# Two norms between attention and a scan: a shorter chain of small VectorE instructions, and two statistics exchanged

**Trace summary.** The page is one execution under the profiler, slowest core; times in us unless marked ns, Lnnn a source line. Parts: engine busy times, 40 slices in busy tenths (PEclk is TensorE's granted clock), DMA queues, the critical chain, the costliest instruction groups (busy, mean ns, idle before and its releaser), DMA issues.

```text
span 128.1 us, 4775 instructions; the slowest of 8 cores (127.1 to 128.1 us)
## 1 busy us (share of the span) xinstructions
PE 119.6 (93%) x2033; PEld 82.0 (64%) x1862; DVE 93.9 (73%) x403; ACT 89.8 (70%) x168; POOL 44.9 (35%) x84
## 2 busy tenths in 40 slices
PE   2999898999999999699889999999999999999991
PEld 0334453775867859597357777777777777777760
DVE  5888888377998989828676767677766666677662
ACT  4007897899999769973079697795959689595500
POOL 6931969307803156743051013130211313031200
PEclk9999999999999999999999999999999999999999
DMA  3999502211121111100000001001010100101101
GB/s 110 209 271 328 201 26 60 73 36 31 36 56 35 42 50 37 46 0 5 0 0 8 0 0 47 0 5 42 5 42 5 45 3 5 42 5 42 47 0 42
DMA packets 5545, 6.53 MB, mean 51 GB/s; under 512 B 1138, under 2 KB 3892, under 8 KB 5524
## 3 DMA queue, kind: packets, MB, share of 16 engines
q1 hardware_dynamic: 5332, 6.04, 16.2%
q0 software_dynamic: 192, 0.20, 0.6%
HBM read 3.57 MB, written 1.08 MB: 36 GB/s over the span
## 4 chain that ended last, share of the span: by engine, by line
PE 76%; DVE 6%; DMA 5%; ACT 5%; issue 3%; POOL 2%; SPq 1%; DVEq 0%; POOLq 0%; ACTq 0%
PE ps_qk L1056 8%; PE ps_t L1293 7%; PE ps_s L1293 7%; PE ps_s L1026 6%; DMA qq<-qkl 5%; PE ps_v L1014 4%; PE ps_o L1293 4%; PE ps_qk L1293 4%; PE ps_x L1293 4%; PE ps_v L1293 4%; PE ps_o L1014 3%; PE ps_t L1123 2%; POOL qkl L390 2%; PE ps_s L1240 2%; PE ps_t L1110 2%
## 5 line engine op out<-in xcount | busy, mean ns | idle before, releaser
L390 POOL TENSOR_TENSOR qkl<-qk,qq 128x512 f16<-128x512 f32 x8 | 9.4, 1172 | 15.8 <-DVE qq L874 8.0
L1026 PE MATMUL ps_s<-blank 128*128 128x512 f16 x31 | 10.1, 491 | 2.3 <-DVE blank L740 2.3
L1326 PEld LDWEIGHTS <-wsh 128*128 128x128 f16 x127 | 12.2, 96 | 0.0
L1318 PEld LDWEIGHTS <-wsh 128*128 128x128 f16 x127 | 12.1, 96 | 0.0
L891 DVE TENSOR_REDUCE nmax<-ps_s 128x8 bf16<-128x1024 f32 x8 | 9.8, 1219 | 2.3 <-PE ps_s L1082 2.3
L460 POOL TENSOR_TENSOR xrl<-xr,xrh 128x128 f16<-128x128 f32 x7 | 2.9, 419 | 24.1 <-ACT xr L617 24.1
L617 ACT ACTIVATE xlh<-xo,affine 64x128 f16<-64x128 f32 x15 | 9.1, 605 | 1.5 <-DVE affine L735 1.2
L617 ACT ACTIVATE xl<-xo,affine 64x128 f32<-64x128 f32 x14 | 8.5, 605 | 0.2
L557 ACT ACTIVATE gst<-gst,eps 128x1 f32<-128x1 f32 x2 | 0.6, 294 | 11.3 <-DVE gst L711 11.3
L647 ACT ACTIVATE res<-xo,wtb 64x128 f32<-64x128 f32 x16 | 8.2, 515 | 0.3
L1026 PEld LDWEIGHTS ps_s<-blank 128*128 128x128 f16 x31 | 3.7, 125 | 7.5 <-issue 3.8
(11 more groups left out here) (343 smaller groups left out, 511.2 us busy)
## 6 DMA issues: line engine op xcount, KB each, us to landing
raw<-x_taps SPq DMA_DIRECT2D x8, 256.0 KB, 7.9
out<-og SPq DMA_DIRECT2D x8, 132.0 KB, 1.7
xo<-x_rows SPq DMA_DIRECT2D x3, 256.0 KB, 3.0
kk<-kk SPq DMA_DIRECT2D x16, 32.0 KB, 1.9
qq<-qkl SPq DMA_DIRECT2D x16, 32.0 KB, 1.9
kl<-qkl SPq DMA_DIRECT2D x10, 32.0 KB, 1.9
wtb<-w_conv SPq DMA_DIRECT2D x1, 289.0 KB, 6.6
xo<-x_rows SPq DMA_DIRECT2D x2, 128.0 KB, 5.2
```

The lines of the kernel that those rows point to most:

```text
L390: nc.gpsimd.tensor_tensor(qkl[s][:], qk[s % 2][:], qq[s][:], ALU.subtract).then_inc(qkl_done, 1)
L1026: nc.tensor.matmul(to, blank[:, 0:P], blank[:], start=True, stop=True)
L1318: nc.tensor.ldweights(wsh[:, 0, :])
L1326: nc.tensor.ldweights(wsh[:, 0, :])
```

**Timings so far.**

| | before |
|---|---|
| time, median of 3 runs | 130.19 us (129.96 to 134.06) |
| the profiled execution's own time | 129.88 us |
| its span, slowest core | 128.1 us (cores 127.1 to 128.1) |
| TensorE busy | 119.6 us, 93% |
| VectorE busy | 93.9 us, 73% |
| ScalarE busy | 89.8 us, 70% |
| GpSimd busy | 44.9 us, 35% |
| chain that ended last, by engine | TensorE 76%, VectorE 6%, DMA 5%, ScalarE 5%, issue 3%, GpSimd 2% |

**Task.**

```python
x = x + attention_of_conv(gn(x))      # 3x3 convs, dilation 2, to q, k, v; attention along each row of 128
x = x + column_scan(gn(x))            # from the last column to the first

def gn(v):                            # one mean and variance for each of 32 channels, over 64x128 pixels
    return (v - m) / sqrt(var + 1e-5)

def step(h, xcol):                    # 128 columns, one after the other
    g = relu(conv5(xcol + h) + b)
    return g, g
```

**Change tried.** In the refinement, with r the root, v the reciprocal and b the base, before computes `over = b*v`, `square = r*r*v`, `step = (square - 3)*r` and `affine = over*step`. After computes `square = r*r*v`, `over = b*v*r` and `affine = (square - 3)*over`, where `square` is read as a broadcast operand of a `scalar_tensor_tensor`. `over` moves from `gathered` to `corrected`, behind the wait for the root, in both norms; `gst` is one column narrower. At the end of attention the statistics of group 7 are issued before those of group 6.

```diff
@@ -710,29 +710,29 @@
                 dve.wait_ge(gn_rows, which + 1)
                 nc.vector.bn_aggr(gst[:, 0:2], ps_x[:, 0:R * parts[which].shape[2]]).then_inc(agg_ok, 1)
                 dve.wait_ge(agg_ok, which + 1)
-                inverse = gst[:, 4:5]
                 nc.vector.tensor_scalar(gst[:, 2:3], gst[:, 1:2], EPS, None, ALU.add).then_inc(eps_added, 1)
                 if which == 0:
                     nc.vector.tensor_scalar(base[0][:, 1:4], signs[:], gst[:, 0:1], -0.5 * X_SCALE, ALU.mult, ALU.mult).then_inc(base_ok, 1)
                 else:
                     nc.vector.tensor_scalar(base[1][:, 1:2], gst[:, 0:1], 0.5, None, ALU.mult).then_inc(base_ok, 1)
                 dve.wait_ge(eps_added, which + 1)
-                nc.vector.reciprocal(inverse, gst[:, 2:3]).then_inc(inverse_ok, 1)
+                nc.vector.reciprocal(gst[:, 4:5], gst[:, 2:3]).then_inc(inverse_ok, 1)
                 if which == 0:
                     weights_max()
+
+
+            def corrected(which, done):
+
+                root, inverse, square = (gst[:, i:i + 1] for i in range(3, 6))
+                dve.wait_ge(inverse_ok, which + 1)
+                dve.wait_ge(std_ok, which + 1)
+                nc.vector.tensor_scalar(square, root, root, inverse, ALU.mult, ALU.mult).then_inc(square_ok, 1)
                 dve.wait_ge(base_ok, 3 + which)
-                dve.wait_ge(inverse_ok, which + 1)
-                nc.vector.tensor_scalar(over[which][:], base[which][:], inverse, None, ALU.mult).then_inc(over_ok, 1)
-
-
-            def corrected(which, done):
-
-                root, inverse, square, step = (gst[:, i:i + 1] for i in range(3, 7))
-                dve.wait_ge(std_ok, which + 1)
-                link(nc.vector.tensor_scalar(square, root, root, inverse, ALU.mult, ALU.mult))
-                link(nc.vector.tensor_scalar(step, square, 3.0, root, ALU.subtract, ALU.mult))
+                nc.vector.tensor_scalar(over[which][:], base[which][:], inverse, root, ALU.mult, ALU.mult).then_inc(over_ok, 1)
+                dve.wait_ge(square_ok, which + 1)
                 dve.wait_ge(over_ok, which + 1)
-                nc.vector.tensor_scalar(affine[which][:], over[which][:], step, None, ALU.mult).then_inc(done, 1)
+                nc.vector.scalar_tensor_tensor(affine[which][:], square.to_broadcast(over[which].shape), 3.0, over[which][:],
+                                               ALU.subtract, ALU.mult).then_inc(done, 1)
 
             nc.vector.memset(eps[:], EPS).then_inc(eps_ok, 1)
             for s in range(4):
@@ -953,9 +953,9 @@
                 cols = xo[:, (2 * NG - 2 + t) * W:(2 * NG - 1 + t) * W]
                 last = nc.vector.scalar_tensor_tensor(cols, frm, unscale_v[:], cols, ALU.mult, ALU.add)
                 last.then_inc(resid if t else resid_first, 1)
-            stats2(NG - 2)
             dve.wait_ge(resid_first, 1)
             stats2(NG - 1)
+            stats2(NG - 2)
 
             dve.wait_ge(bn2, NG)
             last_parts(1, bst[:, NG - 3:NG, :])
```

More of the change, by code:

```diff
@@ L154, in build @@
         first = sb("first", [P, 2])
-        gst = sb("gst", [P, 7])
+        gst = sb("gst", [P, 6])
         gr_hi = sb("gr_hi", [P, 2, COLS + 2], F16)
@@ L241, in build @@
         chain = sem("chain"); bn1 = sem("bn1")
-        gn_in = sem("gn_in"); gn_rows = sem("gn_rows"); std_ok = sem("std_ok"); agg_ok = sem("agg_ok"); own_ok = sem("own_ok"); base_ok = sem("base_ok"); eps_added = sem("eps_added"); inverse_ok = sem("inverse_ok"); over_ok = sem("over_ok"); inner_ok = sem("inner_ok"); gn1_ok = sem("gn1_ok"); gn2_ok = sem("gn2_ok")
+        gn_in = sem("gn_in"); gn_rows = sem("gn_rows"); std_ok = sem("std_ok"); agg_ok = sem("agg_ok"); own_ok = sem("own_ok"); base_ok = sem("base_ok"); eps_added = sem("eps_added"); inverse_ok = sem("inverse_ok"); square_ok = sem("square_ok"); over_ok = sem("over_ok"); inner_ok = sem("inner_ok"); gn1_ok = sem("gn1_ok"); gn2_ok = sem("gn2_ok")
         xn_done = sem("xn_done"); xn1_ok = sem("xn1_ok"); hi0_rest = sem("hi0_rest"); hi_done = sem("hi_done"); lo_done = sem("lo_done")
```

**Forecast.** Where the change acts, a latency chain between the two layers, not an engine's throughput, was taken to bound the kernel. Savings of 0.19 + 0.25 + 0 = 0.44 us took 130.19 to 129.7 us, between 129.3 and 130.2 in 8 of 10 cases.

**Effect.** The kernel now needs 0.91% more time.

Over 23 runs each the kernel after took 131.80 us (median, 130.44 to 135.66) and the kernel before 130.29 us (129.69 to 134.42). The ratio is 1.0091 with a 95% interval of 1.0066 to 1.0116: the change costs about 1.2 us. The ratio goes by the runs that are within 1.5% of the fastest and have no half of the chip at a lower clock, which are 18 of the 23 of the kernel after.

A forecast was written before the change was run, and what follows sets the result against it.

The forecast's parts named there:

- The statistics in the other order: End of attention: group 7's statistic goes first while GpSimd adds group 6; both end near 61.61, not 61.80, 0.19 us less.
- One dependent start less: Second norm's root tail: product and scaled base are independent, so one of three dependent starts is dropped, priced at 0.25 us.
- The first norm's 0.25 us: First norm: the same saving is worth 0, as the first normalised columns wait for ScalarE, in a table load to 12.04.
- The strongest way to be slower: Earlier statistic stretches GpSimd's add while the shifted first norm disturbs attention's transfers: gain eaten, some 0.4 us added, 130.6.

**Why the prediction was wrong.**

The prediction forecast 129.7 us, 0.44 us less than before, and 131.80 us was measured against 130.29. Point by point:

- **The statistics in the other order save 0.19 us.** Right. From GpSimd's add on group 6 to the norm's aggregate it is 2.19 us and was 2.38.
- **One dependent start less saves 0.25 us at the second norm.** Right, with a size of 0.22: the first columns follow 1.83 us after the aggregate's start, and did 2.05 us. With these two parts of the change alone, a typical core ended 0.4 us earlier (127.1 against 127.5 us, median of all core spans), but the kernel took 1.0002 (0.9972 to 1.0032) of before. The metric is the slowest of eight cores, and in the profile of this kernel and in that of the kernel before the slowest core loses 1.0 and 1.1 us to a late transfer at the last group. The prediction took a core's gain for the kernel's; whether these delays alone ate the gain is not shown.
- **The first norm's 0.25 us is worth nothing, as ScalarE is in its table load and "only GpSimd starts a little earlier".** This is the step that failed. With the first norm changed alone the kernel took 131.62 us, a ratio of 1.0128 (1.0053 to 1.0202). ScalarE indeed gained nothing. But with GpSimd and VectorE both starting earlier, VectorE's split of the weights into high and low halves lasts 0.74 instead of 0.48 us, and behind it a 16 KB packet of instructions that had started behind the first move of K between partitions (19.01 us on core 0, the move's last packet at 18.88) starts ahead of its end (18.79). The prediction priced the result's earlier coming by the engines that wait for it, and not by the transfers behind them.
- **The strongest way to be slower** was put at the attention stage's transfers, disturbed by the shifted first norm, which was the right place; but its size of 0.4 us was too small (1.2 us measured), and at 130.6 us it lay outside the stated range. Its other half, that the earlier statistic stretches GpSimd's add, did not come (0.73 us, before 0.72).

The main cause of the loss is that packet. On seven of the eight cores of the profile the move of K lands late (on core 0 after 3.6 us instead of 1.9), and group 0's first row maximum comes 11.4 to 11.7 us after the first norm's aggregate instead of 9.9. Of these 1.5 to 1.8 us, 0.7 to 1.3 are left at the second norm's aggregate, the gain of 0.19 already counted, and the typical core of the kernel after ends at 128.3 us, that of the kernel before at 127.5 (medians of the core spans). The rest of the kernel's loss goes with TensorE's clock. Where its idle time of 1.7 to 2.0 us, spent waiting for K, is followed by a fall of the granted clock to 0.50, as on five cores of a profiled execution with the first norm changed alone, some 1.5 us more are lost. Of the 18 runs of the kernel after that the ratio goes by, the three in which no core has a mean clock of 0.983 or less took 130.4 to 130.8 us, the others 131.3 to 132.2. The one core where the move got through lost nothing and ended 0.5 us ahead of before.

That it is the packet and not the norm shows in the kernel before with a single blank matmul of 64 columns added at an idle place of TensorE: 131.85 us, a ratio of 1.0134 (1.0070 to 1.0198), with the packet ahead of the move's end and the first row maximum at 11.77 us on the core that was hit. It also shows in the changed kernel with one blank matmul less, on a core whose weight split still took 0.74 us: there the packet came behind the move, and the first row maximum at 9.96 us. And in the changed kernel one wait, which lets GpSimd start behind VectorE's weight split, brought the packet back behind the move on all profiled cores and the time to 130.12 us (0.998 of before, 0.9943 to 1.0018).

What stays open is the link between the two: why the kernels with a weight split held up by 0.26 us mostly have an instruction packet that starts some 0.2 us earlier against the K move. The held-up split does not fix it, as the one core shows that had it and no loss. It is not the length of VectorE's program (two instructions added at its end: 131.51 us), and not the earlier result of the norm (a dummy instruction that restored the old timing: 131.73 us). The trace has no record of when a packet is asked for. Which of GpSimd and VectorE is the stretched one goes with starts 0.09 instead of 0.08 us apart, which was seen and not tested. Open is also why the clock falls on some cores and not on others after a wait of the same length.

**What to carry to other kernels.**

A gain off the critical path is not free of effect: ask which transfer or which engine's start it moves, and by how much that one clears its neighbour. Where a transfer on the critical path clears an instruction packet by 0.1 us (18.88 against 19.01 here), a change of two instructions ahead of it can cost more than the change was to bring; compare the DMA view of that window first, and read every core's time of the first milestone, not the slowest core's chain alone. With the slowest of eight cores as metric, 0.4 us on the typical core can be missing from the time (ratio 1.0002), as when one core has an event of 1 us.

**What the runs showed of the hardware.**

- An instruction packet of 16 KB takes 0.9 to 1.5 us at this place, and a move of 1 KB packets caught behind it lands about 1.7 us later (3.6 instead of 1.9 us). On the 32 profiled cores that were hit, what needs the move starts 1.5 to 1.8 us after the packet's end.
- GpSimd's 128x256 normalisation and VectorE's 128x384 split of the weights take 0.69 and 0.48 us when VectorE starts 0.08 us behind GpSimd, and 0.55 and 0.74 us when it starts 0.09 us behind (once, at 0.083 us, also 0.55 and 0.74); with GpSimd started 0.18 us behind, 0.59 and 0.48 us.
- After 1.7 to 2.0 us in which TensorE waited, the granted clock went from 1.00 to 0.50 for about 3 us on some cores; on others, after a wait as long, it stayed at 1.00 (first norm alone, core 0: first row maximum at 11.98 us, the second 3.9 us later).
- `scalar_tensor_tensor` on 128x2 with a broadcast operand took 0.16 us, the `tensor_scalar` with a pointer in its place 0.23 us.
